# Attention products in 64x64 quadrants of TensorE, low products in every step

## The diff under test

Each 64x128 product of scores and first products becomes two 64x64 products, in the four quadrants of the array. The low products leave the group of eight and are made step by step, 5 steps behind the scores, in quadrants too: 64 keys of a half by 64 columns of V, into both accumulators. The sums stay in groups of eight. The last low product of a block now signals that its accumulators are complete, and ScalarE evacuates bank a one exponential later.

```diff
--- before.py
+++ after.py
@@ -501,13 +501,15 @@
                     tensor.wait_ge(s_lo, max(last_tile_on(2 * i), last_tile_on(2 * i + 1)) + 1)
                 else:
                     tensor.wait_ge(s_p32, i - 1)
-                ks, qs = slice(kp * 128, (kp + 1) * 128), slice(qb * 512, (qb + 1) * 512)
+                qs = slice(qb * 512, (qb + 1) * 512)
                 for t, (k_, q_) in enumerate(((kh, qh), (kh, ql), (kl, qh))):
                     for j in range(2):
                         rows = slice(64 * j, 64 * j + 64)
-                        op = tensor.matmul(ps_s[i % 2][:, j * 512:(j + 1) * 512], k_[h % 2][rows, ks],
-                                           q_[h % 2][rows, qs], start=(t == 0), stop=(t == 2),
-                                           tile_position=(64 * j, 0))
+                        for m in (0, 64):
+                            op = tensor.matmul(ps_s[i % 2][m:m + 64, j * 512:(j + 1) * 512],
+                                               k_[h % 2][rows, kp * 128 + m:kp * 128 + m + 64],
+                                               q_[h % 2][rows, qs], start=(t == 0), stop=(t == 2),
+                                               tile_position=(64 * j, m))
                 op.then_inc(s_S, 1)
 
             def pv_hi(i):
@@ -526,32 +528,33 @@
                 for j in range(2):
                     for half, dst in enumerate((a, b)):
                         rows = slice(64 * half, 64 * half + 64)
-                        op = tensor.matmul(dst, vh[h % 2][rows, kp + 16 * j],
-                                           pup[i % PRING][rows, j * 512:(j + 1) * 512, 1],
-                                           start=(kp == 0 and j == 0),
-                                           stop=(kp == NKP - 1 and j == 1),
-                                           tile_position=(64 * half, 0))
+                        for m in (0, 64):
+                            tensor.matmul(dst[m:m + 64, :], vh[h % 2][rows, kp + 16 * j, m:m + 64],
+                                          pup[i % PRING][rows, j * 512:(j + 1) * 512, 1],
+                                          start=(kp == 0 and j == 0), stop=False,
+                                          skip_group_check=True, tile_position=(64 * half, m))
+
+            def pv_lo(i):
+                h, kp, n = head_of(i), kp_of(i), i // NKP
+                tensor.wait_ge(s_plo, i + 1)
+                for j in range(2):
+                    for half, k in enumerate((2 * n % 3, (2 * n + 1) % 3)):
+                        rows = slice(64 * half, 64 * half + 64)
+                        op = tensor.matmul(acc[k][64 * j:64 * j + 64, :], vh[h % 2][rows, kp + 16 * j, 0:64],
+                                           plo[i % PRING][rows, j * 512:(j + 1) * 512],
+                                           start=False, stop=(kp == NKP - 1),
+                                           skip_group_check=True, tile_position=(64 * half, 64 * j))
                 if kp == NKP - 1:
                     op.then_inc(s_A, 1)
 
-            def pv_lo(gr):
+            def sums(gr):
                 i0 = gr * G
-                h, n = head_of(i0), i0 // NKP
-                b = acc[(2 * n + 1) % 3]
-                tensor.wait_ge(s_plo, i0 + G)
+                n = i0 // NKP
                 if kp_of(i0) == 0:
                     if n == 0:
                         tensor.wait_ge(s_lo, last_tile_on(6) + 1)
                     else:
                         tensor.wait_ge(s_cs, n)
-                for i in range(i0, i0 + G):
-                    kp = kp_of(i)
-                    for q in range(0, 128, 32):
-                        j, e = divmod(q, 64)
-                        tensor.matmul(b[q:q + 32, :], vh[h % 2][:, kp + 16 * j, e:e + 32],
-                                      plo[i % PRING][:, j * 512:(j + 1) * 512],
-                                      start=False, stop=False, skip_group_check=True,
-                                      tile_position=(0, q))
                 for i in range(i0, i0 + G):
                     kp = kp_of(i)
                     for j in range(2):
@@ -627,14 +630,19 @@
                     scores(i)
                 if i == NS:
                     block(0, 1, 0, 4)
-                low_due = i >= LB and (i - LB) % G == G - 1
-                low_first = low_due and (i - LA) % NKP == 0
-                if low_first:
-                    pv_lo((i - LB) // G)
+                sums_due = i >= LB and (i - LB) % G == G - 1
+                sums_first = sums_due and (i - LA) % NKP == 0
+                if sums_first:
+                    pv_lo(i - LB - 1)
+                    pv_lo(i - LB)
+                    sums((i - LB) // G)
                 if LA <= i < NS + LA:
                     pv_hi(i - LA)
-                if low_due and not low_first:
-                    pv_lo((i - LB) // G)
+                if i > LB and (i - LB) % G != 0 and not sums_first:
+                    pv_lo(i - LB - 1)
+                if sums_due and not sums_first:
+                    pv_lo(i - LB)
+                    sums((i - LB) // G)
             for q in range(NQD + 1):
                 for k, P, a, b in products(q):
                     if (k, P) != (0, 1):
@@ -814,7 +822,7 @@
                                   bias=bv_sb[:, p:p + 1]).then_inc(s_ah, 1)
 
             for i in range(NS):
-                if i % NKP == 3 and i >= NKP:
+                if i % NKP == 4 and i >= NKP:
                     evac_a(i // NKP - 1)
                 if i >= 2:
                     exps(i)
```

## The program it belongs to

```python
def _L0_attn_ref(x, qkv_w, qkv_b, proj_w, proj_b):   # x (4, 4096, 1024), 16 heads of 64
    ...
    q, k, v = (qkv[0], qkv[1], qkv[2])
    attn = jnp.einsum('bhqd,bhkd->bhqk', q, k) * scale
    attn = jax.nn.softmax(attn, axis=-1)
    out = jnp.einsum('bhqk,bhkd->bhqd', attn, v)
    ...
xn = _layernorm(x, axis=-1)
x = x + _L0_attn_ref(xn, ...) + _L0_ffn_ref(xn, ...)   # the second: 2 of 8 experts, gelu, two layers
```

## Baseline

| what | value |
|---|---|
| time, median of 3 runs | 3257.0 us (3255.19 to 3257.45) |
| profiled execution, its own time | 3255.5 us |
| its span (core 7, the slowest) | 3253.9 us |
| granted TensorE clock by core | 0.998 to 1.000 |
| PE busy | 3204.4 us (98%), 25736 products |
| DVE busy | 2198.5 us (68%) |
| ACT busy | 1626.7 us (50%) |

### Its profile

The page is one execution under the profiler, slowest core; times in us unless marked ns, Lnnn a source line. Parts: engine busy times, 40 slices in busy tenths (PEclk is TensorE's granted clock), DMA queues, the critical chain, the costliest instruction groups (busy, mean ns, idle before and its releaser), DMA issues.

```text
span 3253.9 us, 66956 instructions; the slowest of 8 cores (3247.1 to 3253.9 us)
## 1 busy us (share of the span) xinstructions
PE 3204.4 (98%) x25736; PEld 1435.5 (44%) x25736; DVE 2198.5 (68%) x2397; ACT 1626.7 (50%) x1744; POOL 166.9 (5%) x141
## 2 busy tenths in 40 slices
PE   6999999999999999999999999999999999999999
PEld 2444444444444444444444444444444444444444
DVE  6555556666578778888788887887887536544463
ACT  3222223323377777777777777777776403121220
POOL 1222212211000000000000000000000000000000
PEclk9999999999999999999999999999999999999999
DMA  7485476976621220212102122021210643683342
GB/s 224 120 222 170 136 222 180 235 207 195 176 97 41 55 53 3 67 41 55 53 3 67 41 54 54 2 68 41 54 54 2 200 125 115 185 236 116 101 140 94
DMA packets 222117, 350.11 MB, mean 108 GB/s; under 512 B 27864, under 2 KB 140504, under 8 KB 215920
## 3 DMA queue, kind: packets, MB, share of 16 engines
q1 hardware_dynamic: 217072, 329.03, 36.0%
q0 software_dynamic: 4736, 16.80, 1.7%
HBM read 234.98 MB, written 110.78 MB: 106 GB/s over the span
## 4 chain that ended last, share of the span: by engine, by line
PE 94%; DVE 2%; DMA 2%; issue 1%; ACT 0%; DVEq 0%; SPq 0%; ACTq 0%
PE ps_s L508 21%; PE ps_a L529 10%; PE ps_c L561 7%; PE ps_s L612 5%; PE ps_s L616 5%; PE ps_s L614 5%; PE ps_a L551 5%; PE ps_x L529 5%; PE ps_s L481 2%; PE ps_s L483 2%; PE ps_s L482 2%; PE ps_x L551 2%; PE ps_s L477 2%; PE ps_s L479 2%; PE ps_s L478 2%; PE ps_a L481 1%
## 5 line engine op out<-in xcount | busy, mean ns | idle before, releaser
L1216 DVE SCALAR_TENSOR_TENSOR plo<-p 128x1024 bf16<-128x1024 f32 x1024 | 1190.7, 1218 | 316.8 <-ACT p L744 315.6
L744 ACT ACTIVATE p<-ps_s,nsh 128x1024 f32<-128x1024 f32 x1024 | 1133.4, 1115 | 418.4 <-PE ps_s L508 406.6
L529 PE MATMUL ps_a<-p,vh 64*128 64x512 bf16 x2752 | 629.9, 384 | 2.0 <-issue 1.7
L529 PE MATMUL ps_x<-p,vh 64*128 64x512 bf16 x1344 | 410.4, 384 | 1.0 <-issue 1.0
L508 PE MATMUL ps_s<-qh,kh 64*128 64x512 bf16 x2048 | 399.1, 377 | 1.1
L508 PE MATMUL ps_s<-qh,kl 64*128 64x512 bf16 x2048 | 400.1, 375 | 0.0
L508 PE MATMUL ps_s<-ql,kh 64*128 64x512 bf16 x2048 | 399.2, 374 | 0.0
L612 PE MATMUL ps_s<-op,wr 128*128 128x512 bf16 x800 | 303.2, 379 | 3.8 <-DVE qb L1283 2.8
L616 PE MATMUL ps_s<-op,wr 128*128 128x512 bf16 x800 | 303.2, 379 | 0.0
L614 PE MATMUL ps_s<-op,wr 128*128 128x512 bf16 x800 | 303.2, 379 | 0.0
L529 PEld LDWEIGHTS ps_a<-p,vh 64*128 64x128 bf16 x2752 | 196.5, 94 | 160.3 <-issue 22.4
(11 more groups left out here) (249 smaller groups left out, 4341.8 us busy)
## 6 DMA issues: line engine op xcount, KB each, us to landing
wr<-WS_s SPq DMA_DIRECT2D x280, 256.0 KB, 2.7
WS_s<-wos SPq DMA_DIRECT2D x20, 1024.0 KB, 6.4
xn<-xN SPq DMA_DIRECT2D x32, 512.0 KB, 9.2
xt<-xT SPq DMA_DIRECT2D x16, 1024.0 KB, 14.9
V_s<-vt SPq DMA_DIRECT2D x16, 1024.0 KB, 5.0
vh<-V_s SPq DMA_DIRECT2D x16, 1024.0 KB, 12.0
WS_s<-woa SPq DMA_DIRECT2D x20, 768.0 KB, 5.0
op<-XO_s SPq DMA_DIRECT2D x14, 1024.0 KB, 8.5
```

Of the source, the lines that this page charges most:

```text
L529: op = tensor.matmul(dst, vh[h % 2][rows, kp + 16 * j], pup[i % PRING][rows, j * 512:(j + 1) * 512, 1], start=(kp == 0 and j == 0), stop=( ...
L744: scalar.activation(out=p32[i % PRING][:], in_=ps_s[i % 2][:], func=AF.Exp, scale=0.125, bias=nsh[:, h // 2:h // 2 + 1]).then_inc(s_p32, 1)
L1216: vector.scalar_tensor_tensor(out=plo[i % PRING][:], in0=p32[i % PRING][:], scalar=PSCALE, in1=pup[i % PRING][:, :, 1], op0=ALU.mult, op1= ...
```

## Expected

The prediction took TensorE to set the pace in attention (last-ending chain 94% PE). Costs of 7 us for scores and 3 us for evacuation, less 4 us gained, gave +6 us: 3263 us, between 3230 and 3320 us.

## On the chip

The kernel now needs 1.2% more time.

The changed kernel takes 3290.5 us (median of 4 runs, 3287.2 to 3314.1) against 3257.2 us before: a ratio of 1.0118, 95% interval 1.0071 to 1.0165, slower by 33 us on the medians. On core 4, the slowest after the change, the records of TensorE fill the same time as before, 3205.3 us against 3204.4 us, but the span grew from 3251.1 to 3288.0 us: idle time of TensorE rose from 46.7 to 82.7 us.

What follows compares the result with a forecast made beforehand.

Steps and rivals of the forecast that it cites:

- the 6 us in the sum: Whole kernel: forecast net change of +6 us, from costs of 7 and 3 us less a gain of 4 us.
- 3 x 0.002 x 1024: Scores in attention: places of four at 0.213 to 0.218 us instead of 0.213 cost 7 us in the middle.
- an instruction stream that could starve TensorE: TensorE: the doubled instruction stream, now sustained instead of for a burst, could starve it; above the likeliest case, no size.
- the quadrants need the same places: TensorE in attention: quadrants keep 3 + 2 + 1 + 1 places a step, with four instructions and weight loads in each.
- lift TensorE's wait for ScalarE: Stretch before a burst: spreading low products lifts the wait, 0.015 x 1024 = 15 us at most, 4 counted.
- the 1.10 us computed: Stretch before a burst: TensorE alone needs 3 x 0.213 + 0.46 = 1.10 us, against score starts 1.115 us apart.
- The later evacuation of a block's accumulators: Block ends: evacuation after the last low product and one more exponential may show, 0.05 us each at some of 64, 3 us.
- The strongest way to the other side: Attention steps: lockstep with ScalarE hides more, own pace 5 x 0.213 = 1.07 us, 46 us back less 10 cost, 3221 us.

## Review

### Why the prediction was right on the side and short on the size

The kernel became slower, as forecast, and 3290 us lies in the range of 3230 to 3320 us. But the 6 us in the sum were made of other things than the 33 us measured. With the stops almost gone, by moving the loads, the changed kernel takes 3246.8 and 3248.5 us, about 10 us less than the kernel before. So the side came out right by luck: the loss came from a cause that the sum had left out, and what the sum did count is on balance a gain. The sum also has a slip: 3 x 0.002 x 1024 is 6 us and not 7, so it gives +5.

- The main cause: **TensorE starved for instructions while a head's data were loaded.** Splitting every product raised its stream from 18 to 28 products a step, each with a weight load, and its 16 KB blocks of instructions were needed every 7.0 us instead of every 10.6 us. While the 3 MB of K, Q and V, with or without 1 MB of reciprocal sums, filled the 16 DMA engines, the blocks came late (none in the 13 us ahead of the first long stop), and TensorE stood still in 17 stops of up to 4.0 us, 35.1 us in attention against 3.5 us before. Each stop ended 2.3 to 3.0 us after the start of a block. With a sixteenth of the bytes in these loads the changed kernel took 3246.8 us and the gaps were 1.7 us; with all bytes, but the loads of K and Q one block of queries later and V's two blocks later, it took 3246.8 and 3248.5 us. The prediction named an instruction stream that could starve TensorE, but only as a reason for the upper end of its range: it gave it no term, though the trace of before already had, on core 4, three stops of that kind, one of 1.2 us that ends at 1119.8 us. This is the step that failed.
- A part that nobody had counted: after four of the five longest stops the granted clock was at its lower level for part of the work, 0.60 to 0.72 over the 4 to 6 us behind each, 7 us lost in all. After a fifth, of 3.46 us, it was not. With the loads moved or small, the granted clock of attention on this core was 1.00.
- The forecast that the quadrants need the same places held. Score places are 0.21 to 0.22 us apart in both kernels, so the 7 us for scores at up to 0.218 us a place were not there.
- That low products in every step, instead of in groups of eight, lift TensorE's wait for ScalarE was right in direction and mis-sized. It was put at 4 us of at most 15; away from the stops two groups of eight steps went from 25.42 to 25.27 us, 10 us over attention. A step without sums is 1.32 us, that is the 1.10 us computed and one place for the low products, and ScalarE idles 0.2 us in each. Behind the 10 us stand two larger terms: with split products but the low ones left in groups of eight, two groups took 25.66 us (15 us worse over attention), and making the low products in every step gave 25 us against that.
- The later evacuation of a block's accumulators, put at 3 us, showed with 4.6 us, but not spread over 64 block ends. It was seven waits of 0.65 us, one every second head, where ScalarE's bias addition (1.14 us) stood just ahead of it; with that addition made two steps later they became seven of 0.17 us.

For core 4 the account is: 31.6 us more of instruction gaps, 4.6 us of evacuation, 7 us of clock, less 10 us of pace: 33 us, where its span grew by 36.9 us. Some 4 us stay open. The strongest way to the other side, a step of 1.07 us of its own, did not occur: scores and first products of a step still took 1.10 us.

### What to carry to other kernels

In this kernel, splitting the products into tiles that run side by side left the places of TensorE as they were, but it costs instructions: work out how long a block of instructions lasts and compare it with the longest burst of DMA. Next to bursts of some 17 us (1112 to 1129 us in the first) 10.6 us a block lost 3.5 us of attention, and 7.0 us a block lost 35.1 us. Move or split the burst where the block loses: the same loads issued 25 and 50 us later turned 33 us lost into about 10 us gained. Before mixing tile shapes in a step, count the turns: with only the low products in 64x64 tiles, 0.21 us a step cost 170 us net, more than anything the quadrants could bring.

### What the runs showed of the hardware that was not expected

- An instruction block that comes late stops TensorE with its semaphores all met, even between two products of the same place: 3.46 us, and the trace names no one for it ("issue"). The stop ended 2.7 us after the late block started. It had begun 12.9 us after the start of the block before, at 7.0 us a block; so I estimate that no more than about two blocks were in store.
- Four of the 17 stops on core 4, of 3.21 to 4.05 us, were followed by TensorE at its lower clock for part of the next 4 to 6 us: 7 us lost behind 14.2 us of stops. One stop of 3.46 us and all shorter ones were not.
- Turning between 64x128 and 64x64 products costs 0.09 us one way and 0.12 us the other, beyond a place.
- Splitting scores and first products left their places at 0.21 to 0.22 us, and still cost 15 us over attention where the low products stayed in groups and eight exponentials followed each other without a gap (9.02 us for eight instead of 8.92 us). Why is open.
